# A language-model tower: row maxima turned on VectorE, weight sums sent first, constant rows by transfers

### What does this kernel compute?

```python
h = tok_table[x] + pos_emb                      # (2, 2048, 192)
qkv = layernorm(h) @ w_qkv                      # v is not used
q, k = 12 heads of 16 channels each
score = einsum('binh,bjnh->bijn', q, k) * 192 ** -0.5
weight = softmax(score, axis=2)                 # over all 2048 keys j
h = h + einsum('bijn,bjnh->binh', weight, k) @ w_out
# then a mixture of 8 experts (top 2, 192 -> 768 -> 192) and a
# tridiagonal recurrence over the tokens, both added to h
```

### What was edited?

The maxima (128 x 16, padded to 32 columns) are turned by VectorE's transpose, which works within blocks of 32x32; GpSimd cuts the turned tile and sends it through memory itself, at the 10th key tile instead of the 13th. SyncE sends the weight sums ahead of the query and key loads, and a load waits for the one before it and no longer for itself. Rows 48 to 63 of k6 and q6 are filled by transfers from two small tiles; before, GpSimd filled rows 32 to 63.

```diff
@@ embed_and_project, sync
+                sp.wait_ge(fills_made, 2)
+                for dst, src in ((g.k6, row_ones), (g.q6, row_zeros)):
+                    wide = dst[MAX_ROW:UP].rearrange("r a h n -> r (a h n)").rearrange("r (x n) -> r x n", n=CW)
+                    sp.dma_start(wide, src[:].unsqueeze(1).to_broadcast([UP - MAX_ROW, wide.shape[1], CW])
+                                 ).then_inc(g.rows_set, 16)
@@ embed_and_project, gpsimd: made first, ahead of the gathers; the fills behind the gathers go
+                pool.memset(row_ones[:], 1.0).then_inc(fills_made, 1)
+                pool.memset(row_zeros[:], 0.0).then_inc(fills_made, 1)
...
-                pool.wait_ge(const_made, 4)
-                pool.memset(g.k6[32:UP], 1.0).then_inc(g.rows_set, 1)
-                pool.wait_ge(g.rows_set, 1)
-                pool.memset(g.q6[32:UP], 0.0).then_inc(g.rows_set, 1)
@@ attention
-        neg_max = sb("neg_max", [P, KT])
-        neg_rows_f = sb("neg_max_rows", [KT, P])
-        neg_rest = sb("neg_rest", [KT, P])
-        neg_parts = sb("neg_max_parts", [KT, MR, P], BF16)
+        neg_max, neg_turned = sb("neg_max", [P, 32]), sb("neg_max_turned", [P, 32])
+        neg_rest = sb("neg_rest", [P, 32])
+        neg_parts = sb("neg_max_parts", [P, MR, 32], BF16)
@@ load_k (load_q alike)
+            sp.wait_ge(k_in, gg * 16 * LOADS)
             start_k(sp, g, gg)
-            sp.wait_ge(k_in, (gg + 1) * 16 * LOADS)
@@ sync
-        def turn_max(sp, i):
-            sp.wait_ge(max_ready, i + 1)
-            sp.dma_start(g.max_rows[:].rearrange("k p -> p k"), neg_max[:], allow_slow_non_contiguous=True).then_inc(max_out, 16)
-            sp.wait_ge(max_out, 16 * (i + 1))
-            if i > 0:
-                sp.wait_ge(cut, 4 * i)
-            sp.dma_start(neg_rows_f[:], g.max_rows[:]).then_inc(max_in, 16)
...
-                turn_max(sp, 0)
-                for i in range(STEPS):
-                    if i > 0:
-                        if i + 3 < STEPS:
-                            sp.wait_ge(scored, i * TURN)
-                            load_q(sp, i + 3)
-                        if i % QC == 0 and i // QC + 1 < NG:
-                            load_k(sp, i // QC + 1)
-                        invert_sums(sp, i - 1)
-                    if i + 1 < STEPS:
-                        turn_max(sp, i + 1)
+                for i in range(1, STEPS):
+                    invert_sums(sp, i - 1)
+                    if i + 3 < STEPS:
+                        load_q(sp, i + 3)
+                    if i % QC == 0 and i // QC + 1 < NG:
+                        load_k(sp, i // QC + 1)
@@ gpsimd, cut_max (the four operations now on neg_turned, [P, 32])
-                    pool.wait_ge(max_in, 16 * (i + 1))
+                    pool.wait_ge(max_ready, i + 1)
...
+                    pool.dma_start(g.max_parts[:], neg_parts[:]).then_inc(max_out, 16)
+                    pool.wait_ge(max_out, 16 * (i + 1))
                     for part in range(MR):
                         pool.dma_start(q6[MAX_ROW + part:MAX_ROW + part + 1, ds(i % 4, 1), :, :].rearrange("r a h n -> r (a h n)"),
-                                       neg_parts[:, part, :]).then_inc(m_in, 16)
+                                       g.max_parts[:].rearrange("(b k) r j -> r k b j", k=32)[part, 0:KT]).then_inc(m_in, 16)
...
-                        if kt == 12:
+                        if kt == LEAD + 1:
                             cut_max(i + 1)
@@ vector, whole_rows
-                    nc.vector.tensor_reduce(neg_max[:], part_max[:].rearrange("p h t c -> p (h t) c"), AX.X,
-                                            ALU.max, negate=True).then_inc(max_ready, 1)
+                    nc.vector.tensor_reduce(neg_max[:, 0:KT], part_max[:].rearrange("p h t c -> p (h t) c"), AX.X,
+                                            ALU.max, negate=True).then_inc(max_made, 1)
+                    dve.wait_ge(max_made, i + 2)
+                    if i > 0:
+                        dve.wait_ge(cut, 4 * i)
+                    nc.vector.transpose(neg_turned[:], neg_max[:]).then_inc(max_ready, 1)
```

More of the change, by code:

```diff
@@ L128, in embed_and_project @@
         rem = sb("qk_rem", [P, 3, CW])
+        row_ones, row_zeros = sb("row_ones", [UP - MAX_ROW, CW], BF16), sb("row_zeros", [UP - MAX_ROW, CW], BF16)
         ps_ta, ps_tb = ps("ps_ta", [P, CW]), ps("ps_tb", [CB, CW])
@@ L138, in embed_and_project @@
         const_made = sem("a_const_made")
+        fills_made = sem("a_fills_made")
         pe_pos = sem("a_pe_pos")
@@ L189, in _ @@
                     store(i)
-                hold(sp, g.rows_set, 2)
+                hold(sp, g.rows_set, 32)
                 start_k(sp, g, 0)
@@ L439, in attention @@
         swept, reduced = sem("b_swept"), sem("b_reduced")
-        max_ready, max_out, max_in = sem("b_max_ready"), sem("b_max_out"), sem("b_max_in")
+        max_made, max_ready, max_out = sem("b_max_made"), sem("b_max_ready"), sem("b_max_out")
         cut = sem("b_cut")
@@ L466, in load_k @@
         def load_k(sp, gg):
+            sp.wait_ge(k_in, gg * 16 * LOADS)
             start_k(sp, g, gg)
-            sp.wait_ge(k_in, (gg + 1) * 16 * LOADS)
         def load_q(sp, i):
+            sp.wait_ge(q_in, i * 16 * LOADS)
             start_q(sp, g, i)
-            sp.wait_ge(q_in, (i + 1) * 16 * LOADS)
-        def turn_max(sp, i):
-            sp.wait_ge(max_ready, i + 1)
-            sp.dma_start(g.max_rows[:].rearrange("k p -> p k"), neg_max[:], allow_slow_non_contiguous=True).then_inc(max_out, 16)
-            sp.wait_ge(max_out, 16 * (i + 1))
-            if i > 0:
-                sp.wait_ge(cut, 4 * i)
-            sp.dma_start(neg_rows_f[:], g.max_rows[:]).then_inc(max_in, 16)
         def invert_sums(sp, i):
@@ L500, in _ @@
             def _(sp):
-                sp.wait_ge(k_in, 16 * LOADS)
-                sp.wait_ge(q_in, 16 * LOADS)
                 load_q(sp, 1)
@@ L542, in cut_max @@
                 def cut_max(i):
-                    pool.wait_ge(max_in, 16 * (i + 1))
+                    pool.wait_ge(max_ready, i + 1)
                     if i > 0:
-                        pool.wait_ge(m_in, 16 * MR * i)
-                    pool.tensor_copy(neg_parts[:, 0, :], neg_rows_f[:]).then_inc(cut, 1)
+                        pool.wait_ge(max_out, 16 * i)
+                    pool.tensor_copy(neg_parts[:, 0, :], neg_turned[:]).then_inc(cut, 1)
                     pool.wait_ge(cut, 4 * i + 1)
-                    pool.tensor_tensor(neg_rest[:], neg_rows_f[:], neg_parts[:, 0, :], ALU.subtract).then_inc(cut, 1)
+                    pool.tensor_tensor(neg_rest[:], neg_turned[:], neg_parts[:, 0, :], ALU.subtract).then_inc(cut, 1)
                     pool.wait_ge(cut, 4 * i + 2)
@@ L554, in cut_max @@
                     pool.wait_ge(cut, 4 * i + 4)
+                    if i > 0:
+                        pool.wait_ge(m_in, 16 * MR * i)
+                    pool.dma_start(g.max_parts[:], neg_parts[:]).then_inc(max_out, 16)
+                    pool.wait_ge(max_out, 16 * (i + 1))
                     for part in range(MR):
                         pool.dma_start(q6[MAX_ROW + part:MAX_ROW + part + 1, ds(i % 4, 1), :, :].rearrange("r a h n -> r (a h n)"),
-                                       neg_parts[:, part, :]).then_inc(m_in, 16)
+                                       g.max_parts[:].rearrange("(b k) r j -> r k b j", k=32)[part, 0:KT]).then_inc(m_in, 16)
                 def normalise(i):
@@ L571, in _ @@
                     copy_v(0, kt)
-                pool.wait_ge(g.rows_set, 2)
+                pool.wait_ge(g.rows_set, 32)
                 pool.wait_ge(ones_made, 2)
@@ L688, in row_tile @@
                     if kt == 0 and i > 0:
-                        dve.wait_ge(max_ready, i)
+                        dve.wait_ge(max_made, i + 1)
                     h0, t, quarters = sweep_part(kt)
@@ L698, in whole_rows @@
                     if i > 0:
-                        dve.wait_ge(max_out, 16 * i)
-                    nc.vector.tensor_reduce(neg_max[:], part_max[:].rearrange("p h t c -> p (h t) c"), AX.X,
-                                            ALU.max, negate=True).then_inc(max_ready, 1)
+                        dve.wait_ge(max_ready, i)
+                    nc.vector.tensor_reduce(neg_max[:, 0:KT], part_max[:].rearrange("p h t c -> p (h t) c"), AX.X,
+                                            ALU.max, negate=True).then_inc(max_made, 1)
+                    dve.wait_ge(max_made, i + 2)
+                    if i > 0:
+                        dve.wait_ge(cut, 4 * i)
+                    nc.vector.transpose(neg_turned[:], neg_max[:]).then_inc(max_ready, 1)
                 def invert(i):
@@ L707, in invert @@
                     nc.vector.reciprocal(inv[:], sums[:]).then_inc(inv_ready, 1)
+                nc.vector.memset(neg_max[:], 0.0).then_inc(max_made, 1)
                 for kt in range(KT):
@@ L1681, in build @@
```

(2 more changed lines are left out.)

### What does the profiler show before the change?

One profiled execution on the slowest core, in us unless ns is written; L12 is line 12 of the kernel. 1 busy time (PEld: TensorE's weight loads), 2 busy tenths in 40 slices (PEclk: granted clock), 3 DMA queues, 4 the chain that ended last, 5 costly groups with the idle time before them and its releaser, 6 DMA issues. The chain is left out here.

```text
span 1802.8 us, 40136 instructions
## 1 busy us (share of the span) xinstructions
PE 1566.6 (87%) x14310; PEld 794.8 (44%) x14311; DVE 1287.9 (71%) x2120; ACT 1112.0 (62%) x2031; POOL 395.8 (22%) x629
## 2 busy tenths in 40 slices
PE   6796499988997999799979999997946989999992
PEld 2242033322332233233323333324935989999992
DVE  4667799978996899699969999932566465544552
ACT  2142088877886788688868888895237434444440
POOL 7401000110011011100110011010001555555561
PEclk9996599998999999899989999999958999999996
DMA  4064300030013000300030000001340212222224
GB/s 136 32 149 103 90 11 14 17 46 14 15 17 46 15 17 14 49 14 15 14 49 14 14 14 15 6 8 41 128 130 18 36 31 37 39 39 37 37 37 151
DMA packets 129963, 77.10 MB, mean 43 GB/s; under 512 B 72257, under 2 KB 121073, under 8 KB 129825
## 3 DMA queue, kind: packets, MB, share of 16 engines
q1 hardware_dynamic: 112354, 57.77, 14.0%
q0 software_dynamic: 17472, 17.42, 5.7%
HBM read 48.20 MB, written 26.44 MB: 41 GB/s over the span
## 5 line engine op out<-in xcount | busy, mean ns | idle before, releaser
L693 DVE TENSOR_REDUCE part_max<-ps_sweep 128x2 f32<-128x1024 f32 x768 | 901.2, 1219 | 82.6 <-PE ps_sweep L612 75.5
L679 ACT ACTIVATE probs<-ps_score 128x512 f32<-128x512 f32 x1482 | 797.0, 601 | 247.3 <-PE ps_score L600 241.5
L600 PE MATMUL ps_score<-q_pieces,k_pieces 112*32 112x512 bf16 x5928 | 459.7, 385 | 18.9 <-DMA q_pieces<-neg_max_parts 13.1
L624 PE MATMUL ps_out<-probs,v_group 128*32 128x512 f32 x3072 | 401.3, 598 | 2.8 <-ACT probs L679 1.8
L612 PE MATMUL ps_sweep<-k_pieces,q_pieces 48*128 48x512 bf16 x1536 | 284.2, 403 | 83.2 <-DVE part_max L693 66.9
L600 PEld LDWEIGHTS ps_score<-q_pieces,k_pieces 112*32 112x32 bf16 x5928 | 134.2, 95 | 352.6 <-ACT probs L679 224.3
L612 PEld LDWEIGHTS ps_sweep<-k_pieces,q_pieces 48*128 48x128 bf16 x1536 | 73.5, 93 | 336.7 <-DVE part_max L693 164.2
L1374 ACT ACTIVATE mixed_all<-ps_h 128x768 f32 (+1 forms) x71 | 57.6, 811 | 209.3 <-PE ps_h L1283 209.3
L1282 PE MATMUL ps_h<-e_x_t_a,mixed_all 128*128 128x128 f32 x852 | 167.3, 278 | 2.5 <-DVE e_x_t_b L1395 1.8
L1283 PE MATMUL ps_h<-e_x_t_b,mixed_all 65*128 65x128 f32 x852 | 166.2, 276 | 0.0
L1291 PE MATMUL ps_y<-w_all,mixed_all 128*128 x852 | 155.0, 332 | 12.0 <-issue 10.1
(11 more groups left out here) (258 smaller groups left out, 1291.2 us busy)
## 6 DMA issues: line engine op xcount, KB each, us to landing
qk_parts<-qk_parts_sb SPq DMA_DIRECT2D x24, 384.0 KB, 3.0
k_pieces<-qk_parts SPq DMA_DIRECT2D x72, 128.0 KB, 6.1
q_pieces<-qk_parts SPq DMA_DIRECT2D x288, 32.0 KB, 1.9
w_all<-in_w_dram SPq DMA_DIRECT2D x8, 576.0 KB, 8.2
expert_sums<-zero_rows SPq DMA_DIRECT2D x1, 3072.0 KB, 11.2
x_rows<-x SPq DMA_DIRECT2D x8, 384.0 KB, 2.6
w_a<-in_w_dram SPq DMA_DIRECT2D x8, 384.0 KB
f_sums<-expert_sums SPq DMA_DIRECT2D x8, 384.0 KB, 6.6
```

The costliest lines, as they stand in the source:

```text
L600: ins = nc.tensor.matmul(banks[score_bank(u)][c:c + 32, :], k6[0:KR, (i // QC) % 2, h, kt * P + c:kt * P + c + 32], q6[0:KR, i % 4, h, :], ...
L624: ins = nc.tensor.matmul(ps_out[32 * h:32 * (h + 1), :], vcur[:, kt, h, :], probs[:, kt % 2, h, :], start=(kt == 0), stop=(kt == KT - 1))
L679: nc.scalar.activation(probs[:, kt % 2, h, :], banks[score_bank(u)], ACT.Exp, scale=SCALE).then_inc(exped, 1)
L693: nc.vector.tensor_reduce(part_max[:, h0:h0 + 2, t, c], ps_sweep[n][:], AX.X, ALU.max).then_inc(reduced, 1)
```

### How fast was the old version?

| what | value |
|---|---|
| median of 3 runs (lowest, highest) | 1830.81 us (1795.16, 1835.89) |
| the profiled execution's own time | 1804.59 us |
| its span, mean granted clock | 1802.8 us, 0.938 |
| busy in the span: PE, DVE, ACT, POOL | 87%, 71%, 62%, 22% |
| attention's steps | 220.5 to about 1235 us |
| DVE L693, one reduction of the sweep | 1219 ns, 768 of them |
| DVE L700, the whole rows' reduction | 219 ns, first at 191.0 us; some others at 595.18, 769.03 and 943.37 us, four steps apart |
| DVE L365, four scalings in another turn (at 77.46 us) | 1.25 us |
| issue of max_rows<-neg_max for step 0 (L477) | 203.35 us |
| 430 to 472 us: busy PE, DVE, ACT | 41.42, 39.81, 36.56 us |

### What was expected?

The prediction took VectorE to set the pace of attention's undisturbed steps. Its terms, 10 + 11 + 42 - 9 = 54 us, gave 1751 us off the profiled execution and 1777 off the median; it predicted 1763 us, range 1735 to 1790.

### Faster or slower?

The kernel now needs 4.9% less time.

The changed kernel took 1712.01 us (median of 4 runs, 1702.08 to 1721.67) against 1815.85 us for the kernel before (4 runs, 1795.16 to 1835.89). The ratio is 0.9512, with a 95% interval of 0.9418 to 0.9606. The profiled execution took 1703.41 us, 101.2 us less than that of before. The predicted time was 1763 us, range 1735 to 1790.

What follows compares the result with a forecast made beforehand.

Steps and rivals of the forecast that it cites:

- the four waits of VectorE at the group boundaries: Attention's group boundaries: VectorE waits 44.2 us for weight sums behind key transfers; sending the sums first gains 42 us.
- The transposes: Attention steps: VectorE's wait for its own reduction and a transpose add 0.4 us in each of 24, about 9 us.
- VectorE sets the pace of a step: Undisturbed attention steps: 32 VectorE reductions take 39 us of a step of about 40.8 us.
- The start of attention: Maxima ready at 191 us are sent at 203.35; with GpSimd taking them directly, scores begin about 209.5, gaining 11 us.
- late maxima as a danger of the new path: Step heads: the round trip lands late, TensorE waits 3 us in 24 steps, about 1835 us; slower given 0.03.
- The fills: Before attention: GpSimd's fills slow VectorE's scalings, TensorE stands 11.07 us; about 11 back, less 1 or 2 for new fills.

### Why the direction was right and the size half of what came

**The main cause: the weight sums no longer wait for the key loads, 52 to 56 us.** The prediction took the four waits of VectorE at the group boundaries, 44.2 us in the trace, and gave them back nearly whole, as 42 us. The place and the mechanism were right: with the loads put back ahead of the sums, each waited for until it had landed, the kernel took 1765.7 us instead of 1712.0, and four steps in 24 grew from 40.17 us to between 52.3 and 53.7 us. (For 8.7 us of this, at the first boundary, SyncE only stood until the keys had landed. The change removed that standing together with the order, and no run parts the two.) The step of the prediction that failed here was to price a boundary at VectorE's wait alone: the size was short, because the wait is not all that a boundary costs. While VectorE waits, TensorE runs out of work, its granted clock falls to 0.5 of full (1.2 GHz), and it stays there for 6 to 8 us after VectorE is back; VectorE then waits 2.2 to 2.5 us more for TensorE, 10.0 us over the four boundaries of the kernel before. So a wait of 11.7 us made a step 13.8 us longer there. The 44.2 and 10.0 us are 54.2 of the 56.5 us that the four long steps lost between the two profiles; no run held the clock up during such a wait, so that it is the clock that makes the second wait is read from the traces.

**The transposes cost next to nothing, where 9 us were taken off.** The prediction held that VectorE sets the pace of a step, from its 39 us of reductions in about 40. That step of it was wrong, and the 0.4 us a step came from no row. With eight more transposes in each step, 1.6 us of work, a step grew by 0.10 us. TensorE is busy 867.7 of the 883.7 us of 22 steps, VectorE 835.1. VectorE stands idle about 0.27 us in every 5 us, waiting for TensorE's next sweep, and small operations go in there. The change's own transpose (0.21 us) shows as at most 0.1 us a step: 40.07 to 40.14 us in quiet steps before, 40.17 after.

**The start of attention: 11 us forecast, 11.2 us measured.** The maxima no longer wait in SyncE's queue behind other transfers: ready at 191.26 us, they were sent at 203.35 us. From ready maxima to the first scores it was 29.3 us, and 16.4 us in the changed kernel. With everything else undone and only GpSimd's sending kept, the stretch from the first reduction of the sweep to the second whole-row reduction was 77.0 us, against 87.5 before and 76.3 in the changed kernel.

**The heads of the steps: not in the sum at all.** The prediction named late maxima as a danger of the new path; it was a fault of the old one. Before, the last transfers of the maxima were issued 16.8 us after VectorE's whole-row reduction had started (242.23 to 258.98 us), some 2 us before the next step began at about 260.9 us; they take 1.6 us to land. TensorE waited 6.1 us for them in all over the steps. The changed kernel has them issued 5.5 us after it (200.53 to 206.07 us), and no wait of TensorE for them is left. Between the two profiles the steps outside the boundaries differ by 3.4 us, and no run gives the waits' part in it. A kernel before with only its constant rows filled by transfers took 955.3 us for the 22 steps instead of 943.6, with 13.6 us of waits for the maxima against 6.1. That the old path costs more in most runs than in the one profiled would fit the medians: with only GpSimd's sending kept the kernel took 1784.7 us against 1816.9, 32 us less, of which the profiles explain 17. This remainder is argued and not shown; the varying first stage, told next, would fit it as well.

**The fills: 10 us forecast, 9 to 14 us in the kernel before, up to 29 us between single executions.** The prediction saw VectorE's scalings held up by GpSimd's fills and TensorE standing for 11 us, and counted only the standstill, less 1 us. That the fills hold VectorE up is shown: its tensor_scalar took 4.7 us instead of 0.17 and ended with the fill, when only the key rows were filled by GpSimd. The page "SBUF — State Buffer" of the Trainium skill, section "Who interferes with whom", names tensor_scalar among the operations that can enter a mode in which they use a port pair shared with GpSimd; whichever engine issues first keeps the pair, and the other blocks until it is done. It leaves a VectorE operation free that has at most one SBUF input and is in no such mode. The trace agrees: that fill had begun at 45.45 us and the tensor_scalar at 54.50 us, while the layer norm's statistics ran beside the fill at 1.14 us for four, as always. The scalings of the kernel before last as long as its two fills (21.62 us).

The missed part is what TensorE does behind the standstill. In a run that had reached full rate at 37 us, with the fills and the loads put back, TensorE stood 8.7 us before its next transpose, the granted clock fell to 0.5 and stayed for 51 us, and the stage ended 28.8 us later than without the fills. In the profile of the kernel before, the matmuls ran at half rate from the start to 91 us. How much this costs differs from run to run, because the time at which TensorE first reaches full rate does too: in the profiles with both fills by transfer it was 38, 39, 59 and 80 us, and the first reduction came at 124.2, 125.0, 133.5 and 143.0 us; with both fills on GpSimd it came at 153.0, 154.7 and 183.8 us. The kernel before was still at half rate when its fills came, so its profile did not lose a full rate to them. A kernel with its fills by transfer that reached full rate late, at 80 us, began its sweep at 143.0 us, 11.7 us before the kernel before, which is about the 11 us of the standstill. So of the 30.5 us between the two profiles, 11 to 12 are the standstill. The other 19 go with the first rise at 38 instead of 91 us, which no run ties to the change: as far as is shown, that is luck of these two executions. Taking the fills out of the kernel before gave 9.0 us in the medians (1807.9 against 1816.9) and 14 us by the ratio. With the fills put back in the changed kernel the median was 1733.6 against 1712.0, but the ratio to the kernel before was the same (0.9513 and 0.9512), so that difference is not clear of noise. What fixes the time of the first rise stays open.

The sum, then: 10 + 11 + 42 - 9 = 54 us was forecast. The two profiles give 30.5 + 11.2 + 56.5 + 3.4 - 0.7 = 100.9 us, where the cost of the transposes is inside the steps. The missing 47 us are about 20 for TensorE's half rate in the first stage, 14.5 at the boundaries, and 12 in the other steps, 9 of them a cost that never came. Of the 20 us, 19 are the chance of the first rise; without them the sum is about 82 us, an estimate, where the ratio 0.9512 gives 89 us of 1815.85. The predicted 1763 us lay 51 us over the measured median.

### What carries over to other kernels?

A wait that empties TensorE can cost more than its length where the granted clock falls with it: read the clock and the matmuls' durations behind the wait, and price both. Before a busy engine is taken for the one that sets the pace, see whether its small gaps end on another engine: VectorE with 39 us of reductions in 40 was still being fed by TensorE, and small work on it was nearly free. In a queue that is issued in order, what another engine waits for goes ahead of bulk loads that nobody needs yet, and the queue should not stand for such a load to land.

### What was not expected of the hardware?

- TensorE worked at half rate for very different times at the start, doing the same work: two matmuls of 128x512 float32 took 2.07 us, later 1.12 us, and the change came at 38 to 80 us in kernels without the fills and at 37, 91 and 154 us in kernels with both.
- The profile page's clock row stands near full in that stretch. It shows 1.00 for 50 to 100 us of the kernel before, while the matmuls there take 2.07 us a pair; the same 2.07 us come with 0.50 in the run that had the fills and the loads put back, behind its standstill. The trace has no record of the clock ahead of its first change, so at the start of a kernel the matmul rows have to be read for it.
- A standstill of 8.7 us brought half rate for some 45 us behind it, in which TensorE was busy almost throughout. One of 2.6 us, with the key rows alone filled by GpSimd, was followed by 3.4 us of half rate. One of about 11 us in attention was followed by some 6 us of it.
